# Attention scores over 64 rows of TensorE, and another path for the rows of the maxima

## The diff under test

`SHARE`, the number of heads that share one product's rows, goes from 4 to 2. A product then uses 64 rows (two heads' rows), heads alternate between rows 0 to 63 and 64 to 127, `qop` has two copies of the queries in place of four, and the rows of the maxima number 16 in place of 32. The path from the maxima to these rows was: VectorE join of the two key ranges, VectorE head, VectorE rest, transposes, ScalarE copy, DMA. It becomes: ScalarE copies of the plain maxima to two places of `spread`, transposes, a ScalarE copy scaled by -1 or 1 or 0 that rounds to float32r, a VectorE operation that reads PSUM and makes the rows from it, DMA. The join is gone: the second key range's `maximum` starts from the first's result. The scheduler's table has the new units and, for score products, half the time plus 0.06 us at each change between row shapes. The operand of the filler matmuls is read from a smaller tile.

```diff
-SHARE = 4
+SHARE = 2
...
-        if h:
-            dve("max_join", c - NG, 0.08, ("maximum", LAST_MAX[c]))
-        last = ("max_join", c - NG) if h else ("maximum", LAST_MAX[c])
-        dve("max_head", c, 0.08, last, *if_(c >= 2, ("turn_max", c - 2)))
-        dve("max_rest", c, 0.08, ("max_head", c))
-        pe("turn_max", c, 0.12, ("max_rest", c), *if_(c == 0, ("q_rests", NC - 1)))
-        act("max_rows", c, 0.17, ("turn_max", c), *if_(c >= 2, ("max_placed", c - 2)))
+        act("max_spread", c, 0.35, ("maximum", LAST_MAX[c]), *if_(c >= 2, ("turn_max", c - 2)))
+        pe("turn_max", c, 0.25, ("max_spread", c), *if_(c == 0, ("q_rests", NC - 1)))
+        act("max_heads", c, 0.35, ("turn_max", c), *if_(c >= 2, ("max_rows", c - 2)))
+        dve("max_rows", c, 0.35, ("max_heads", c), *if_(c >= 2, ("max_placed", c - 2)))
...
-        maxparts = [sb(f"maxparts{i}", [P, TH, 2 * MAX_ROWS]) for i in range(2)]
-        maxrows = [sb(f"maxrows{i}", [MAX_ROWS, HALF]) for i in range(2)]
+        spread = [sb(f"spread{i}", [P, TH, MAX_ROWS + SHARE]) for i in range(2)]
+        maxheads, maxrows = ([sb(f"{n}{i}", [MAX_ROWS, HALF]) for i in range(2)] for n in ("maxheads", "maxrows"))
...
-                    to = rowmax[:, g, i, t:t + 1] if whole else first_max[:, g, i, t - TH:t - TH + 1]
+
+                    before = first_max[:, g, i, t - TH:t - TH + 1] if t >= TH else None
+                    to = rowmax[:, g, i, t:t + 1] if whole else before
...
-                                           scalar=MASKED, op0=ALU.add, op1=ALU.max, accum_out=to)\
+                                           scalar=before if at else MASKED, op0=ALU.add, op1=ALU.max,
+                                           accum_out=to)\
...
-                def max_join(n):
...
-                    v.tensor_tensor(maxima_of(n + NG), maxima_of(n + NG), first_max[:, n, :, :], ALU.max)\
...
-                def max_head(c):
...
-                    v.tensor_copy(diagonal(c, 0).bitcast(F32R), maxima_of(c)).then_inc(sem("max_head"), 1)
-
-                def max_rest(c):
-                    dve.wait_ge(sem("max_head"), c + 1)
-                    v.tensor_tensor(diagonal(c, 1).bitcast(F32R), maxima_of(c), diagonal(c, 0), ALU.subtract)\
-                        .then_inc(sem("max_rest"), 1)
+                def max_rows(c):
+
+                    dve.wait_ge(sem("max_heads"), c + 1)
+                    if c >= 2:
+                        dve.wait_ge(maxrows_in[c - 2], 16)
+                    v.scalar_tensor_tensor(maxrows[c % 2][:, :].bitcast(F32R), misc[0:MAX_ROWS, 0:HALF],
+                                           is_max_rest[0:MAX_ROWS], maxheads[c % 2][:, :], ALU.mult, ALU.subtract)\
+                        .then_inc(sem("max_rows"), 1)
...
-                def max_rows(c):
+                def max_spread(c):
+                    g, h = CONTEXTS[c]
+                    act.wait_ge(sem("maximum"), LAST_MAX[c] + 1)
...
+                    step = 2 * SHARE + 1
+                    for part in range(2):
+                        to = spread[c % 2][:, :, part * SHARE:part * SHARE + MAX_ROWS]
+                        to = to.rearrange("p t (a x) -> p t a x", a=HG // SHARE)[:, :, :, 0:(SHARE - 1) * step + 1:step]
+                        last = a.copy(to, rowmax[:, g, :, tiles_of(h)].rearrange("p (a b) t -> p t a b", b=SHARE))
+                    last.then_inc(sem("max_spread"), 1)
+
+                def max_heads(c):
                     act.wait_ge(sem("turn_max"), c + 1)
                     if c >= 2:
-                        act.wait_ge(maxrows_in[c - 2], 16)
-                    a.copy(maxrows[c % 2][:, :], misc[0:MAX_ROWS, 0:HALF]).then_inc(sem("max_rows"), 1)
+                        act.wait_ge(sem("max_rows"), c - 1)
+                    a.activation(maxheads[c % 2][:, :].bitcast(F32R), misc[0:MAX_ROWS, 0:HALF], ACT.Copy,
+                                 scale=max_sign[0:MAX_ROWS]).then_inc(sem("max_heads"), 1)
...
-                    t_.matmul(ps[:, 7, :], still[:, 0:P], still[:, :], start=True, stop=True)
+                    t_.matmul(ps[:, 7, :], still[:, :], still[:, :].unsqueeze(1).to_broadcast([P, BANK // P, P]), start=True, stop=True)
...
-                        last = t_.transpose(misc[0:MAX_ROWS, t * P:(t + 1) * P], maxparts[c % 2][:, t, 0:MAX_ROWS], ident[:, :])
+                        last = t_.transpose(misc[0:MAX_ROWS, t * P:(t + 1) * P], spread[c % 2][:, t, 0:MAX_ROWS], ident[:, :])
```

More of the change, by code:

```diff
@@ L339 @@
 MIX_COLS = 4 * D + D + 7
-LATER_COLS = W + BLOCK + NG * P + 4 * D + EXPERTS + 2
+LATER_COLS = W + BLOCK + NG * P + 4 * D + EXPERTS + 4
 def build_program(nc):
@@ L381, in build_program @@
         end = BLOCK + (NG + 4) * D
-        gate_s, is_rest, head_sign = (later[:, end + a:end + b] for a, b in
-                                      ((0, EXPERTS), (EXPERTS, EXPERTS + 1), (EXPERTS + 1, EXPERTS + 2)))
+        gate_s = later[:, end:end + EXPERTS]
+        is_rest, head_sign, is_max_rest, max_sign = (later[:, end + EXPERTS + n:end + EXPERTS + n + 1] for n in range(4))
         w_s = [sb("w1_s", [P, EXPERTS, HID]), sb("w2_s", [P, EXPERTS, HID])]
@@ L439, in build_program @@
         table_seed = sb("table_seed", [P, 1])
-        still = sb("still", [P, BANK], BF16)
+        still = sb("still", [P, P], BF16)
         identb = sb("identb", [P, P], BF16)
@@ L643, in _ @@
                 v.memset(still[:, :].bitcast(F32), 0.0).then_inc(sem("warm_ready"), 1)
-                for some in maxparts:
-                    v.memset(some[:, :, :], 0.0).then_inc(sem("maxparts_cleared"), 1)
+                for some in spread:
+                    v.memset(some[:, :, :], 0.0).then_inc(sem("spread_cleared"), 1)
                 v.memset(hidden[:, 0:SEQ - W], 0.0).then_inc(sem("unmasked"), 1)
@@ L755, in maximum @@
                         .then_inc(sem("maximum"), 1)
-                def maxima_of(c):
-                    g, h = CONTEXTS[c]
-                    return rowmax[:, g, :, tiles_of(h)]
-                def max_join(n):
-                    dve.wait_ge(sem("maximum"), LAST_MAX[n + NG] + 1)
-                    v.tensor_tensor(maxima_of(n + NG), maxima_of(n + NG), first_max[:, n, :, :], ALU.max)\
[L764 to L770, removed]
@@ L772, in max_head @@
-                def max_head(c):
[L773 to L776, removed]
-                    if c >= 2:
-                        dve.wait_ge(sem("turn_max"), c - 1)
-                    else:
-                        dve.wait_ge(sem("maxparts_cleared"), c + 1)
-                    v.tensor_copy(diagonal(c, 0).bitcast(F32R), maxima_of(c)).then_inc(sem("max_head"), 1)
@@ L925, in _ @@
                          "x1_variance": x1_variance, "x1_normal": x1_normal, "q_rests": q_rests, "k_rests": k_rests, "mask_cast": mask_cast, "maximum": maximum,
-                         "max_join": max_join, "max_head": max_head, "max_rest": max_rest, "reciprocals": reciprocals,
+                         "max_rows": max_rows, "reciprocals": reciprocals,
                          "attended": attended, "z": z_sum, "z_stats": z_stats, "z_moments": z_moments,
@@ L1000, in w_heads @@
                     a.copy(w_head[which][:, some, :].bitcast(F32R), w_s[which][:, some, :]).then_inc(sem("w_heads"), 1)
-                def max_rows(c):
+                def max_spread(c):
+                    g, h = CONTEXTS[c]
+                    act.wait_ge(sem("maximum"), LAST_MAX[c] + 1)
+                    if c >= 2:
+                        act.wait_ge(sem("turn_max"), c - 1)
+                    else:
+                        act.wait_ge(sem("spread_cleared"), c + 1)
+                    step = 2 * SHARE + 1
[5 more added lines that the diff above has]
+                def max_heads(c):
                     act.wait_ge(sem("turn_max"), c + 1)
                     if c >= 2:
-                        act.wait_ge(maxrows_in[c - 2], 16)
-                    a.copy(maxrows[c % 2][:, :], misc[0:MAX_ROWS, 0:HALF]).then_inc(sem("max_rows"), 1)
+                        act.wait_ge(sem("max_rows"), c - 1)
+                    a.activation(maxheads[c % 2][:, :].bitcast(F32R), misc[0:MAX_ROWS, 0:HALF], ACT.Copy,
+                                 scale=max_sign[0:MAX_ROWS]).then_inc(sem("max_heads"), 1)
                 def exponential(e):
@@ L1054, in _ @@
                 units = {"keys_set": keys_set, "turned": turned, "squares": squares, "values_out": values_out, "features": features,
-                         "turned1": turned1, "q_heads": q_heads, "k_heads": k_heads, "v_out": v_out, "w_heads": w_heads, "max_rows": max_rows,
+                         "turned1": turned1, "q_heads": q_heads, "k_heads": k_heads, "v_out": v_out, "w_heads": w_heads, "max_spread": max_spread, "max_heads": max_heads,
                          "exponential": exponential, "context_out": context_out, "att_turned": att_turned,
@@ L1185, in turn_max @@
                 def turn_max(c):
-                    pe.wait_ge(sem("max_rest"), c + 1)
```

(8 more changed lines are left out.)

## The computation

```python
x = x + feature_attention(layernorm(x))      # exp(-q^2/2)*exp(-k^2/2) summed over a head, times v, @ Wo + bo
# x: (4, 1024, 128) float32; 16 heads of 8; 8 experts, hidden 256, top 2
y = layernorm(x)
h = layernorm(y, ln1_scale, ln1_shift)
q, k, v = h @ wq, h @ wk, h @ wv             # each split into 16 heads of 8
scores = einsum("bqhd,bkhd->bhqk", q, k)     # causal mask: later keys are -inf
z = y + softmax(scores / sqrt(8)) @ v @ wo + bo
h2 = layernorm(z, ln2_scale, ln2_shift)
weight = softmax of the top 2 of h2 @ gate_w, zero elsewhere
out = x + z + sum_e weight[:, e] * ((silu(h2 @ w1[e]) * (h2 @ w2[e])) @ w3[e])
```

## Where the time went without the edit

| | before |
|---|---|
| time, median of 3 runs | 185.11 us (184.99 to 185.51) |
| the profiled execution's own time | 185.01 us |
| its span on the slowest core (core 6) | 183.2 us; the 8 cores 179.5 to 183.2 |
| busy over the span: PE / DVE / ACT / POOL | 158.0 / 126.6 / 90.7 / 58.0 us |
| 55 to 70 us: busy PE / DVE / ACT; granted TensorE clock | 9.5 / 14.4 / 3.7 of 15 us; 0.69 |
| 70 to 145 us, five stretches of 15 us: PE busy | 15.0 of 15 us in each; clock 1.00 |
| 70 to 145 us: DVE / ACT busy | 50.4 / 50.6 of 75 us |
| chain that ended last | PE 79%, DVE 13% (L785 alone 6%) |
| granted clock in slices of 4.6 us | half from the 12th to the 14th slice (about 50 to 64 us), else 0.9 or more but for one |

### Profiler output for the unedited kernel

One profiled execution on the slowest core, in us unless ns is written; L12 is line 12 of the kernel. 1 busy time (PEld: TensorE's weight loads), 2 busy tenths in 40 slices (PEclk: granted clock), 3 DMA queues, 4 the chain that ended last, 5 costly groups with the idle time before them and its releaser, 6 DMA issues.

```text
span 183.2 us, 3866 instructions; the slowest of 8 cores (179.5 to 183.2 us)
## 1 busy us (share of the span) xinstructions
PE 158.0 (86%) x1298; PEld 123.1 (67%) x1304; DVE 126.6 (69%) x437; ACT 90.7 (50%) x215; POOL 58.0 (32%) x88
## 2 busy tenths in 40 slices
PE   7999698699600799999999999999999977599993
PEld 2446487676200378788877878888797866499992
DVE  3936868498999996776988999894032146765553
ACT  0946299232000066657665784578578634423330
POOL 7979811169999100000001023113112233200000
PEclk9999999699955599999999999999999999969999
DMA  5679203432420010000000000000000000001000
GB/s 162 176 291 315 82 4 115 146 100 73 147 57 0 23 50 7 11 0 7 4 2 11 0 2 11 2 0 4 7 4 0 2 4 0 0 0 32 2 0 29
DMA packets 7395, 8.61 MB, mean 47 GB/s; under 512 B 848, under 2 KB 6736, under 8 KB 6992
## 3 DMA queue, kind: packets, MB, share of 16 engines
q1 hardware_dynamic: 7088, 7.34, 12.8%
q10 hardware_dynamic: 288, 1.02, 2.0%
HBM read 4.69 MB, written 0.26 MB: 27 GB/s over the span
## 4 chain that ended last, share of the span: by engine, by line
PE 79%; DVE 13%; issue 4%; ACT 1%; POOL 0%; DVEq 0%; POOLq 0%; ACTq 0%
PE ps L1294 14%; PE ps L1205 13%; PE ps L1172 11%; PE ps L1231 10%; PE ps L1316 7%; DVE maxparts L785 6%; PE ps L1077 5%; PE ps L1068 3%; PE ps L1134 3%; PE ps L1215 3%; DVE shared L719 1%; DVE unread L752 1%; PE ps L1189 1%; PE ps L1114 1%; PE ps L1107 1%
## 5 line engine op out<-in xcount | busy, mean ns | idle before, releaser
L752 DVE CUSTOM_DVE_ANT_0 unread<-ps,hidden_s 128x512 bf16<-128x512 f32 (+1 forms) x96 | 53.9, 597 | 11.7 <-PE ps L1172 11.6
L1013 ACT ACTIVATE probs<-ps 128x448 f32<-128x448 f32 (+2 forms) x96 | 44.5, 492 | 16.8 <-PE ps L1215 12.5
L1172 PE MATMUL ps<-kop,qop 128*128 128x512 f32 (+1 forms) x96 | 36.3, 441 | 3.2 <-issue 2.2
L1205 PE MATMUL ps<-qop,kop 128*128 128x256 f32 (+1 forms) x192 | 35.3, 286 | 0.0
L1205 PEld LDWEIGHTS ps<-qop,kop 128*128 128x128 f32 x192 | 29.7, 191 | 5.9 <-ACT probs L1013 2.2
L632 POOL TENSOR_TENSOR w_s<-shared 128x256 f32<-128x256 f32 x16 | 11.7, 731 | 43.4 <-DVE shared L901 36.2
L1172 PEld LDWEIGHTS ps<-kop,qop 128*128 128x128 f32 x96 | 17.5, 204 | 7.4 <-DVE rowmax L752 3.4
L1294 PE MATMUL ps<-h_head,w_head 128*128 128x256 f32 x64 | 20.3, 317 | 0.4
L1231 PE MATMUL ps<-probs,vop 128*32 128x256 f32 (+3 forms) x384 | 20.6, 332 | 0.0
L1316 PE MATMUL ps<-w_s 128*128 128x128 f32 x128 | 17.8, 283 | 1.2 <-DVE shared L810 1.0
L1294 PE MATMUL ps<-h_head,w_rest 128*128 128x256 f32 x64 | 18.5, 289 | 0.0
(11 more groups left out here) (129 smaller groups left out, 264.0 us busy)
## 6 DMA issues: line engine op xcount, KB each, us to landing
w_s<-w SPq DMA_DIRECT2D x3, 1024.0 KB, 7.5
kop<-kparts SPq DMA_DIRECT2D x12, 128.0 KB, 2.1
qop<-qparts SPq DMA_DIRECT2D x16, 64.0 KB, 2.1
hidden_s<-later_params ACTq DMA_DIRECT2D x1, 677.0 KB, 4.8
xs<-x SPq DMA_DIRECT2D x4, 128.0 KB, 3.3
mix_s<-mix_params ACTq DMA_DIRECT2D x1, 323.5 KB, 3.4
yo<-shared SPq DMA_DIRECT2D x4, 64.0 KB, 2.1
xyo<-shared SPq DMA_DIRECT2D x4, 64.0 KB, 2.1
```

Of the source, the lines that this page charges most:

```text
L752: v.tensor_tensor_reduce(out=unread[n % 2][:, 0:end - at], in0=max_b[n % MAX_BANKS][:, 0:end - at], in1=hidden[:, SEQ - W * (t + 1) + at:S ...
L1013: a.activation(probs_of(m)[:, i, 0:WIDTH[m]], exp_b[e % EXP_BANKS][:, 0:WIDTH[m]], ACT.Exp, scale=SCALE)\
L1172: t_.matmul(max_b[n % MAX_BANKS][:, 0:end - at], queries_of(g, i, slice(t * P, (t + 1) * P)), keys_of(g, i, slice(at, end)), start=True, s ...
L1205: last = t_.matmul(exp_b[e % EXP_BANKS][:, at:at + w], keys_of(g, i, slice(jj * P, (jj + 1) * P)), queries_of(g, i, slice(h * HALF + first ...
```

## Expected

Bounds: VectorE's 11.70 us `max_rest` wait beside GpSimd, and TensorE, busy for all of 70 to 145 us. Sum: 185.1 - 11 + 0.5 - 1.5 - 0.5 - 3 = about 169.5; likeliest 169.0 us, range 162.5 to 175.5.

## On the chip

Change in run time: +31.2%.

The changed kernel takes 243.37 us (median of 4 runs, 241.11 to 256.89) against 185.19 us before: 1.3116 times the time, 95% interval 1.3089 to 1.3142. It is 58 us slower. The ratio is taken from fast runs alone (242.78 to 243.08 us); in the others one half of the chip, four cores, ran longer and at a lower clock. The spread of the runs goes with how long each core's TensorE ran at the lower of its two clock levels: in the run of 256.89 us the slowest core had a mean clock of 0.695, in that of 241.11 us 0.779.

What follows compares the result with a forecast made beforehand.

Steps and rivals of the forecast that it cites:

- The row tiles: Score and exponent products on TensorE: neighbours on different row tiles save at most half of some 32 us; 3 us net counted.
- The clock: TensorE would not fall to half clock at 50 us nor pay for some 3 us after the stall: 1.5 us gained.
- The wait of VectorE: VectorE's `max_rest` beside GpSimd's `w_rest`: the 11.70 us wait goes, 11 us off, less about 0.5 us for a longer path.
- GpSimd's four clears of the queries: GpSimd's query clears early in the kernel: half as long, 0.5 us gained.
- The rival named: TensorE's 64-row products: weight loads of 191 ns exposed on half of 288, 27 us, about 199 us; slower 0.04.

## Review

### Why the prediction was wrong

The forecast was 169 us (162.5 to 175.5), with a chance of 0.95 of being faster. The time is 243.4 us. The main cause of the outcome is the row tiles: score products over 64 rows standing among products over 128 rows. With the changed kernel's order and everything else kept, products over all 128 rows take 186.6 us in place of 243.4. Two things make up the loss, changes between the two shapes (258 in the program's order), each of which empties TensorE, and a TensorE clock at half for much longer. Their shares below are estimates, and what holds the clock down stays open.

**The row tiles, forecast 3 us faster, measured 57 us slower: the step that failed.** The prediction took 3 us off for products that run at once on two row tiles. It saw that mask products and contexts would "force changes between the shapes", and put no price on them; it set them off against the gain in one guess. The price is readable only where a trace has such changes: TensorE alone took 0.42 us for a product of 512 columns where the shapes took turns and 0.22 where they did not, so 0.20 us a change, and 0.28 at half clock. All 258 on the path would be 52 us at full clock, more than is estimated below, so not all of them are on it. With the mask products (those that hide later keys) left out 158 changes remain, and cores at full clock through the attention ended at 183 us, as they do with products over all rows. What costs at full clock is thus mostly the mask products, which stand over 128 rows between the exponents of two heads: 100 changes at 0.20 us and 3.5 us for their own columns, 24 us by this estimate. The other side of the sum is small: in the changed kernel's trace only 38 to 41 pairs of products really start together on two row tiles, which by their columns saves 5.6 us, because the two products of one head lie on the same row tile and a mask, a filler (a product whose result nobody reads, put into TensorE's waits) or a wait for ScalarE often comes before the next head's.

**The clock, forecast at full, measured at half for 51 to 106 us of a core's span.** The prediction counted 1.5 us of gain for a clock that would no longer fall. In the kernel before it fell at 48 to 52 us and was back at 62 to 66; in the changed kernel it fell at 53 to 59 us on six of the eight cores and was back only at 132 to 138 (with one break on the slowest). Two cores of one execution give its price: 218.9 us at a mean clock of 0.883 and 239.2 us at 0.779, that is 51 and 106 us at half clock (twice the missing share times the span), or 0.37 us lost for each; the six other cores lie within 1.2 us of the line through these two. Brought to the 14 us at half clock that the cores with all rows had, the first would end near 205 us, an estimate from these spans, against 183 us for all rows. So of a loss of 56 us in that core-to-core comparison (239.2 to 183) about 22 are the changes of shape net of the pairs, near the 24 above, and about 34 the lower clock. The clock came back 8 to 11 us after the 33rd exponential, where the contexts of the second half begin, half of whose exponents have no mask.

**What sets the clock is not settled.** Without the mask products, 158 changes, one program took from 193.1 to 226.9 us, the fast cores at full clock through the attention and 183 us long, the slowest 225 us at a mean clock of 0.73. With 90 changes, but fillers over 64 rows, it took 199.3 us and seven of eight cores were at half clock for 44 to 72 us. TensorE alone held full clock with 60 changes among products of 512 columns, and with nothing but products over 64 rows for 18 us; it lost it only in the pattern of two products of 256 columns over 64 rows and one of 128 columns over 128 rows. Row tiles and changes let it fall; which share is the changes' and which that of the thinner rows was not isolated.

**The wait of VectorE, forecast as 11 us of gain: gone, but worth 4.6 us.** The mechanism was right as far as it went: a VectorE operation that reads and writes SBUF alone waited for GpSimd's 16 `w_rest` operations (11.70 us for 8 elements a partition), and one that reads PSUM took 0.47 us beside them. With the new path alone the kernel took 180.9 us against 185.5, and the first exponential came 10.6 us earlier. The term was mis-sized since the whole wait was carried to the end of the kernel. In that version the lead shrank after the attention, where early experts that had filled TensorE's time now ran as round trips through three engines, one at a time.

**The order, not in the forecast: 5.7 us.** The scheduler was told that score products cost half, and made another order from it, with 17 more fillers. With all rows in that order the kernel took 186.6 us; with the new path in an order made for products over all rows, 180.9. The rest in which these two differ (16 rows of maxima in place of 32, half the clears) is less work, so the order is the likely cause.

**Smaller terms.** GpSimd's four clears of the queries fell from 1.80 to 0.95 us each, as the prediction had it; no run isolates what that is worth.

**The rival named, exposed weight loads and 199 us, was nearer to the mechanism than the forecast.** It took half of the 288 loads as exposed, for products over 64 rows as such. The runs show that loads are hidden within a shape, also on one row tile (0.22 us a product), and exposed at each change. It missed the clock.

The Trainium skill, page TensorEngine Tiling (Array Packing), Key Properties, says: "Changing tiling mode (not just tile) drains the TensorE". The traces agree, 0.20 us a time.

The old subtraction took 11.70 us beside GpSimd and the new operation, which has one of its two inputs in PSUM, 0.47. The Trainium skill, page SBUF — State Buffer, section Who interferes with whom, says that a VectorE operation with two inputs in SBUF contends with a GpSimd one that reads SBUF; both agree. But two inputs are not the only condition in these traces: on one core of the kernel before it was the copy ahead of the subtraction, with a single input in SBUF, that waited, for 11.8 us, and with the row tiles alone it was that copy on all cores, for 3.7 to 11.1 us.

### What to carry to other kernels

Before products are put on row tiles, count in the program's order how often a product over all rows comes between, and give each change a price from a short run of TensorE alone (here 0.20 us at full clock and 0.28 at half); in these runs two tiles doubled the pace only where the small shape alternated between them without a break (0.11 us a product in place of 0.22). Judge TensorE's pace by products per stretch and by the granted clock of every core, not by busy time, which read 30.0 of 30 us at 148, 222 and 275 products alike. Where mask or other products over all rows stand between two heads, look first whether they can be moved (that was not tried): without them a core at full clock ended at 183 us in place of an estimated 205. A wait removed early in a kernel is worth what is left of its lead at the end: follow the lead through a few marks before the whole wait goes into the sum.

### What the runs showed of the hardware

- Products on two different row tiles run at once: 108 products over 64 rows and 512 columns in 12 us, against 36 over 128 rows in 8 us. Half the rows on one tile alone cost as much as all rows (63 in 14 us). The Trainium skill, page TensorE: Matmul & The Clock Gate, section Why this matters for your kernels, says that a single product over 32 rows takes as long as one over 128 and that the gain lies in running tiles together; here that holds for 64 rows.
- A change between products over 64 and over 128 rows cost 0.20 us at full clock (0.42 us a product of 512 columns against 0.22) and about 0.28 at half clock (1.12 us for a group of two changes and 640 columns).
- A VectorE operation that reads and writes SBUF alone, a copy or a subtraction of 8 elements a partition, took up to 11.8 us while GpSimd ran 16 operations of 0.7 us back to back; its usual time is 0.17. On all 16 cores looked at (the kernel before, and row tiles alone) it ended with the last of the 16 operations or one operation earlier, though it stood ready from the first on most.
- The clock differed between cores of one chip in one execution, with one program and work of the same size: 183 us at 0.972 beside 191 us at 0.929 without mask products, and 219 us at 0.907 beside 247 us at 0.786 with the row tiles alone.
